# Whole 128-row blocks, loads by step and a new order of VectorE's steps in the last layer of a two-layer kernel

### What is the reference?

```python
def fp4_quant_dequant(x):                       # BLOCK = 16
    xb = x.reshape(shape[:-1] + (shape[-1] // BLOCK, BLOCK))
    scale = jnp.max(jnp.abs(xb), axis=-1, keepdims=True) / 6.0
    scale = jnp.maximum(scale, jnp.float32(1e-12))
    xn = xb / scale
    idx = jnp.searchsorted(_MID, jnp.abs(xn))
    q = _GRID[idx] * jnp.sign(xn) * scale
    return q.reshape(shape)

def fp4_linear(x, w):
    return jnp.einsum('bsk,nk->bsn', fp4_quant_dequant(x), fp4_quant_dequant(w))

gate = fp4_linear(x, w_gate)                    # x: 4096 rows of 256; w_gate, w_up: 704 x 256
y = fp4_linear(x, w_up)
h = jax.nn.silu(gate) * y                       # 704 wide
return fp4_linear(h, w_down)                    # 256 x 704

x = _layernorm(x + _L0_attn_ref(x, ...), axis=-1)
x = _layernorm(x + _L0_ffn_ref(x, ...), axis=-1)
x = _layernorm(x + _L1_attn_ref(x, ...), axis=-1)
x = _layernorm(x + _L1_ffn_ref(x, ...), axis=-1)
```

### Which lines change?

- The block of 64 is made whole: `hq` gets 64 more columns that GpSimd sets to zero once, as it does the 64 missing rows of `wdnT`. All transposes of h and all down matmuls are then 128 rows by 128, and ScalarE copies the last two blocks in one instruction.
- The rows of the second norm are loaded, and normed, by step (the tiles g, g + 8, g + 16, g + 24) in place of four tiles of one batch, and `enter(0)` waits for seven of the eight groups, `direct` for the eighth.
- In VectorE's turn the seven steps on h come with only steps 0 to 2 on x and the statistics of tile `i + 4` between them; the addition of the down product, steps 3 to 6 on x and the output's statistics follow them.

```diff
--- before.py
+++ after.py
@@ -88,7 +88,6 @@
         x1_steps = x1_rows[0:DUMMY, 0:D].rearrange("(b j p) d -> p b j d", p=P, j=TB)
         x2_steps = x2_rows[0:DUMMY, :].rearrange("(b j p) d -> p b j d", p=P, j=TB)
         p1_tiles = x1_rows[0:DUMMY, D:D + E].rearrange("(i p) d -> p i d", p=P)
-        x2_tiles = x2_rows[0:DUMMY, :].rearrange("(i p) d -> p i d", p=P)
 
 
         W1_CUR = 2 * KT * H
@@ -241,7 +240,8 @@
         qx = [carve(W1, at, D) for _ in range(2)]
         qxT = [carve(W1, at, KT, P) for _ in range(2)]
         silu = carve(W1, at, FI)
-        hq = [carve(W1, at, FI) for _ in range(2)]
+        hq_wide = [carve(W1, at, FT * P) for _ in range(2)]
+        hq = [v[:, 0:FI] for v in hq_wide]
         hqT = carve(W1, at, FT, P)
 
         hq_w, hq_m = [[carve(W1, at, FI) for _ in range(2)] for _ in range(2)]
@@ -448,7 +448,7 @@
             sp.wait_ge(s("scattered0"), 16 * (SLOT_TILES // 2 + 1))
             sp.wait_ge(s("scattered1"), 16 * (SLOT_TILES // 2))
             for g in range(NT // 4):
-                sp.dma_start(X[:, 4 * g:4 * g + 4, :], x2_tiles[:, 4 * g:4 * g + 4, :]).then_inc(s(f"x_in{g}"), 16)
+                sp.dma_start(X4[:, :, g, :], x2_steps[:, :, g, :]).then_inc(s(f"x_in{g}"), 16)
             for n in range(1, BATCHES):
                 load_in(n)
             with sp.Fori(0, NT) as i:
@@ -558,9 +558,15 @@
                 if t + 1 < SLOT_TILES:
                     scatter_rows(t + 1, 1 - t % 2)
                 hand_over(t, t % 2, 16 * (t // 2 + 1))
+            nc.gpsimd.memset(wdnT[FLAST:P, FT - 1, :], 0.0).then_inc(s("pool_step"), 1)
+            pool.wait_ge(s("pool_step"), 4)
+            pool.wait_ge(s("wqT_ready"), 3 * KT)
+            for k in range(2):
+                nc.gpsimd.memset(hq_wide[k][:, FI:FT * P], 0.0).then_inc(s("pool_step"), 1)
+                pool.wait_ge(s("pool_step"), 5 + k)
             pool.wait_ge(s(f"gathered{SLOT_TILES % XRING}"), 16 * (ROUNDS + 1))
             for g in range(NT // 4):
-                roots(g, "ln2_var", "ln2_root", lambda v: v[:, 4 * g:4 * g + 4])
+                roots(g, "ln2_var", "ln2_root", lambda v: step_rows(v, g))
 
 
             steps = {"n": 0, "base": 0}
@@ -838,7 +844,7 @@
                 nc.scalar.copy(wdnT[0:FLAST, FT - 1, k * P:(k + 1) * P], src[0:FLAST, FT - 1, :]).then_inc(s("wqT_ready"), 1)
 
             for g in range(NT // 4):
-                ln_apply(g, "ln2_root", "x2_ready", range(4 * g, 4 * g + LN2_ACT[g]))
+                ln_apply(g, "ln2_root", "x2_ready", range(g, g + TB * LN2_ACT[g], TB))
 
             for n in range(BATCHES):
                 for m in range(SHIFTS + 1):
@@ -865,16 +871,14 @@
                 act.wait_ge(s("down_done"), i + 1)
                 nc.scalar.copy(hqT[:, 0:4, :].rearrange("p k n -> p (k n)"), bank(6)).then_inc(s("hqT_ready"), 1)
                 act.wait_ge(s("hq_transposed"), 2 * i + 2)
-                nc.scalar.copy(hqT[:, 4, :], bank(7)[:, 0:P])
-                nc.scalar.copy(hqT[0:FLAST, FT - 1, :], bank(7)[0:FLAST, P:2 * P]).then_inc(s("hqT_ready"), 1)
+                nc.scalar.copy(hqT[:, 4:FT, :].rearrange("p k n -> p (k n)"), bank(7)[:, 0:2 * P]).then_inc(s("hqT_ready"), 1)
 
             def h_evac_last(i):
                 act.wait_ge(s("hq_transposed"), 2 * i + 1)
                 act.wait_ge(s("down_done"), i + 1)
                 nc.scalar.copy(hqT[:, 0:3, :].rearrange("p k n -> p (k n)"), bank(6)[:, 0:3 * P]).then_inc(s("hqT_ready"), 1)
                 act.wait_ge(s("hq_transposed"), 2 * i + 2)
-                nc.scalar.copy(hqT[:, 3:5, :].rearrange("p k n -> p (k n)"), bank(7)[:, 0:2 * P])
-                nc.scalar.copy(hqT[0:FLAST, FT - 1, :], bank(7)[0:FLAST, 2 * P:3 * P]).then_inc(s("hqT_ready"), 1)
+                nc.scalar.copy(hqT[:, 3:FT, :].rearrange("p k n -> p (k n)"), bank(7)[:, 0:3 * P]).then_inc(s("hqT_ready"), 1)
 
             def rows(i):
                 return Xf[:, bass.ds(i * D, D)] if not isinstance(i, int) else Xf[:, i * D:(i + 1) * D]
@@ -1229,9 +1233,11 @@
             pe.wait_ge(s("wqT_ready"), n)
             pe.wait_ge(s("x2_ready"), NT // 8)
             stay_busy(22, bank(7))
-            pe.wait_ge(s("x2_ready"), NT // 4)
-            pe.wait_ge(s("x2_ready_too"), 5)
+            pe.wait_ge(s("x2_ready"), CARRY)
+            pe.wait_ge(s("x2_ready_too"), sum(n < B for n in LN2_ACT[:CARRY]))
             enter(0)
+            pe.wait_ge(s("x2_ready"), TB)
+            pe.wait_ge(s("x2_ready_too"), sum(n < B for n in LN2_ACT))
             for b in range(BATCHES):
                 if b == 0:
                     direct(0, 0, 1)
@@ -1280,9 +1286,8 @@
                     if r == 4:
 
                         pe.wait_ge(s("qxT_ready"), min(i + 3, NT) if isinstance(i, int) else i + 3)
-                    w = P if r < FT - 1 else FLAST
-                    last = nc.tensor.transpose(psum[3].rearrange("p a n -> p (a n)")[0:w, P * r:P * r + P],
-                                               hq[k][:, P * r:P * r + w], ident[:, :])
+                    last = nc.tensor.transpose(psum[3].rearrange("p a n -> p (a n)")[:, P * r:P * r + P],
+                                               hq_wide[k][:, P * r:P * r + P], ident[:, :])
                     if r in (3, FT - 1):
                         last.then_inc(s("hq_transposed"), 1)
 
@@ -1292,9 +1297,8 @@
                         pe.wait_ge(s("hq_ready"), i + 1)
                     elif r == 3:
                         pe.wait_ge(s("hq_last"), 1)
-                    w = P if r < FT - 1 else FLAST
-                    last = nc.tensor.transpose(bank(6 + r // 3)[0:w, P * (r % 3):P * (r % 3) + P],
-                                               hq[k][:, P * r:P * r + w], ident[:, :])
+                    last = nc.tensor.transpose(bank(6 + r // 3)[:, P * (r % 3):P * (r % 3) + P],
+                                               hq_wide[k][:, P * r:P * r + P], ident[:, :])
                     if r % 3 == 2:
                         last.then_inc(s("hq_transposed"), 1)
 
@@ -1306,8 +1310,7 @@
                             pe.wait_ge(s("down_read"), i - 1)
                     elif r == (3 if isinstance(i, int) and i == NT - 1 else 4):
                         pe.wait_ge(s("hqT_ready"), 2 * i + 2)
-                    w = P if r < FT - 1 else FLAST
-                    last = nc.tensor.matmul(bank(4 + k)[:, 0:D], hqT[0:w, r, :], wdnT[0:w, r, :],
+                    last = nc.tensor.matmul(bank(4 + k)[:, 0:D], hqT[:, r, :], wdnT[:, r, :],
                                             start=(r == 0), stop=(r == FT - 1))
                 last.then_inc(s("down_done"), 1)
 
@@ -1325,6 +1328,7 @@
 
             stay_busy(32, bank(1))
             pe.wait_ge(s("wqT_ready"), n)
+            pe.wait_ge(s("pool_step"), 6)
             pe.wait_ge(s("conv_read"), 4 * BATCHES + 1)
             qx_cols(0, 0)
             gate_up(0, 0)
@@ -1650,11 +1654,11 @@
 
             def ln2_in(g):
                 dve.wait_ge(s(f"x_in{g}"), 32)
-                ln_var(range(4 * g, 4 * g + 4), lambda v: v[:, 4 * g:4 * g + 4], "ln2_var")
+                ln_var(range(g, NT, TB), lambda v: step_rows(v, g), "ln2_var")
 
             def ln2_apply(g):
                 dve.wait_ge(s("ln2_root"), g + 1)
-                for i in range(4 * g + LN2_ACT[g], 4 * g + 4):
+                for i in range(g + TB * LN2_ACT[g], NT, TB):
                     last = V.tensor_scalar(X[:, i, :], X[:, i, :], mv[:, i, 0:1], rstd[:, i:i + 1], ALU.subtract, ALU.mult)
                 if LN2_ACT[g] < 4:
                     last.then_inc(s("x2_ready_too"), 1)
@@ -1765,25 +1769,27 @@
             def tile(i, k, ahead=4, behind=True):
 
                 h_product(i, k)
-                nh = nx = nv = 0
-                if ahead > 3:
-                    v = in_var(i + 4, k)
-                    nv = variance_step(0, nv, *v)
+                nh = nx = nv = no = 0
                 dve.wait_ge(s("h_mul"), i + 1)
-                h, x = h_blocks(i, k), x_blocks(i + 3, 1 - k) if ahead > 2 else None
+                h = h_blocks(i, k)
                 for j in range(7):
-
                     nh = blocks_step(j, nh, *h)
-                    if x:
+                    if j == 0 and ahead > 2:
+                        x = x_blocks(i + 3, 1 - k)
+                    if j < 3 and ahead > 2:
                         nx = blocks_step(j, nx, *x)
-                    if ahead > 3 and j < 2:
-                        nv = variance_step(j + 1, nv, *v)
-                    if behind and j == 2:
-                        add_down(i - 2, k)
-                    if behind and j == 3:
-                        v = out_var(i - 2, k)
-                    if behind and 3 <= j < 6:
+                    if j == 3 and ahead > 3:
+                        v = in_var(i + 4, k)
+                    if 3 <= j < 6 and ahead > 3:
                         nv = variance_step(j - 3, nv, *v)
+                if behind:
+                    add_down(i - 2, k)
```

(6 more changed lines are left out.)

### Where does the old version spend its time?

How to read it: one execution, slowest core, us unless ns; L and a number is a source line. 1 busy time by engine, 2 the same in 40 slices (tenths; PEclk the granted TensorE clock), 3 DMA queues, 4 the chain that set the end, 5 groups by cost and what they waited for, 6 DMA issues and landing times.

```text
span 1024.1 us, 22145 instructions
## 1 busy us (share of the span) xinstructions
PE 963.6 (94%) x6230; PEld 810.2 (79%) x6231; DVE 627.9 (61%) x1819; ACT 427.5 (42%) x1144; POOL 469.8 (46%) x623
## 2 busy tenths in 40 slices
PE   6788889999999999999999999579999999999996
PEld 4436889999999999999999999469776666666664
DVE  6988715555554545454025445341698899999985
ACT  7754634343444444443434343363223333333332
POOL 1032034343434334444343443330268888888873
PEclk9998999999999999999999999879999999999998
DMA  5059855686879889996977755550000000000000
GB/s 176 13 177 359 250 167 161 200 204 198 232 231 258 237 244 270 289 255 191 266 234 208 229 161 153 148 115 2 1 1 17 15 15 15 15 15 15 15 15 26
DMA packets 126029, 148.38 MB, mean 145 GB/s; under 512 B 52560, under 2 KB 104604, under 8 KB 125344
## 3 DMA queue, kind: packets, MB, share of 16 engines
q1 hardware_dynamic: 111288, 128.67, 40.2%
q0 software_dynamic: 13680, 19.05, 9.8%
q10 hardware_dynamic: 1016, 0.14, 0.1%
HBM read 120.19 MB, written 31.84 MB: 148 GB/s over the span
## 4 chain that ended last, share of the span: by engine, by line
PE 82%; DVE 9%; ACT 3%; issue 2%; DMA 1%; POOL 1%; ACTq 0%; POOLq 0%; DVEq 0%; SPq 0%
PE bank L1104 25%; PE bank L1114 24%; PE bank L1272 14%; PE bank L1310 8%; PE bank L1284 2%; DVE W L1371 2%; PE bank L1134 1%; PE bank L1214 1%; PE bank L1203 1%; PE bank L1222 1%; PE bank L930 1%; DMA x_rows<-X,scatter_ids 1%; PE bank L1193 1%; PE bank L1259 1%; PE bank L996 1%
## 5 line engine op out<-in xcount | busy, mean ns | idle before, releaser
L1104 PEld LDWEIGHTS bank<-X,W 128*128 128x128 f32 x2272 | 266.2, 193 | 5.6 <-issue 1.4
L1104 PE MATMUL bank<-X,W 128*128 128x128 f32 x2272 | 267.0, 276 | 1.3 <-ACT X L801 1.2
L1114 PE MATMUL bank<-W,X 128*128 x1136 | 257.0, 379 | 0.7 <-DVE X L1606 0.7
L1114 PEld LDWEIGHTS bank<-W,X 128*128 128x128 f32 x1136 | 210.3, 190 | 26.8 <-issue 1.1
L532 POOL DMA_INDIRECT x_rows<-X,scatter_ids x71 | 114.5, 1613 | 250.8 <-ACT X L806 108.6
L793 ACT ACTIVATE X<-bank,b1T 128x128 f32<-128x128 f32 x568 | 162.2, 369 | 92.0 <-PE bank L1104 90.8
L1606 DVE TENSOR_TENSOR X<-bank,X 128x256 f32<-128x256 f32 x71 | 30.1, 425 | 261.1 <-PE bank L1114 261.1
L1272 PE MATMUL bank<-W 128*128 128x352 f32 x512 | 157.0, 460 | 0.9 <-ACT W L854 0.9
L1595 DVE SCALAR_TENSOR_TENSOR W<-kac,W 128x64 f32<-128x64 f32 x511 | 145.8, 285 | 16.5
L1272 PEld LDWEIGHTS bank<-W 128*128 128x128 f32 x512 | 94.8, 190 | 48.8 <-ACT W L854 1.4
L806 ACT ACTIVATE X<-X 128x256 f32<-128x256 f32 x71 | 36.1, 509 | 204.9 <-DVE X L1606 204.9
(11 more groups left out here) (251 smaller groups left out, 1142.1 us busy)
## 6 DMA issues: line engine op xcount, KB each, us to landing
W<-in_L_ffn_w SPq DMA_DIRECT2D x79, 1024.0 KB, 11.9
x_rows<-X SPq DMA_DIRECT2D x16, 512.0 KB, 8.5
X<-in_L_attn_x SPq DMA_DIRECT2D x8, 512.0 KB, 8.8
t_rows<-k_rows SPq DMA_DIRECT2D x4, 1024.0 KB, 9.0
R<-t_rows SPq DMA_DIRECT2D x4, 1024.0 KB
X<-x_rows SPq DMA_DIRECT2D x8, 512.0 KB, 7.5
out<-X SPq DMA_DIRECT2D x32, 128.0 KB, 1.7
v_rows<-W SPq DMA_DIRECT2D x3, 1024.0 KB, 10.5
```

The lines of the kernel that those rows point to most:

```text
L1104: last = nc.tensor.matmul(bank(2 + 2 * k + hb)[:, P * q:P * q + P], w1_cur[k][:, kt, (4 * hb + q) * P:(4 * hb + q + 1) * P], xgT[k][:, kt, ...
L1114: last = nc.tensor.matmul(bank(6)[:, 0:D], hT[k][:, q, :], W2[:, bass.ds(e * (HT * D) + q * D, D)], start=(q == 0), stop=(q == HT - 1))
```

### How long did it take before?

| what | value |
|---|---|
| median of three runs | 1028.25 us |
| the profiled execution's own time | 1026.3 us |
| its span | 1024.1 us |
| granted TensorE clock, mean over the span | 0.979 |
| PE busy | 963.6 us (94%) |
| VectorE (DVE) busy | 627.9 us (61%) |
| POOL busy | 469.8 us (46%) |
| 780 to 980 us, PE busy | 200.0 of 200 us |
| 780 to 980 us, DVE busy | 182.5 of 200 us |
| 780 to 980 us, POOL busy | 165.4 of 200 us |

### What happened to the run time?

The edit cost 5.9% of the run time.

The changed kernel takes 1087.52 us (median of five runs, 1085.7 to 1089.43) against 1028.25 us: the ratio is 1.0586, 95% interval 1.0566 to 1.0607. The profiled execution took 1085.7 us, its span is 1083.9 us.

The account below looks back on a forecast made before the run. The prediction took TensorE at about 8.25 us or VectorE as the bound: a turn of 8.3 us against 8.55 over some 28 turns gives 7 us, the layer's ends under 1 us; 1020.5 us, range 1016.5 to 1025.5.

Parts of the forecast that it names:

- TensorE gives back 0.3 us a turn with whole blocks: Last layer, down matmuls to next transposes: 2.88 us pass, six whole blocks need 2.55, so 0.3 us a turn is saved.
- without the new order it would just wait for POOL: Last layer's turn: with VectorE's old order kept, TensorE would only wait for POOL, whose work on h precedes the transposes.
- The new order makes the way to POOL's start on h 1 us shorter: Last layer, product into h to POOL's start on h (7.7 us): moving VectorE's other steps behind h leaves 1 us less.
- half of it lost if the root comes late: Last layer: half of the 1 us saved ahead of POOL is lost if the root POOL takes first comes late.
- VectorE's turn is 7.92 us of work and 0.3 to 0.4 us lost between dependent steps, 8.3 us in all: Last layer: VectorE fills 7.92 us, plus 0.3 to 0.4 for lost fillers between dependent steps; turn 8.3 us against 8.55.
- At worst VectorE's turn needs 8.7 us, 1032.5 us in all: Last layer: VectorE's rearranged turn becomes the bound, 28 turns lose 0.15 us each; chance of slower 0.05.
- The norm by steps brings about nothing: Ahead of the convolution: enter(0) starts when the dummy matmuls end (671.99 + 7.70), and these don't change; gain about nothing.

### Why was the prediction wrong?

The prediction was 1020.5 us, range 1016.5 to 1025.5, and faster with a chance of 0.88. The kernel took 1087.5 us. The sign was wrong.

The main cause: two steps of rounding x on VectorE, the mask of the exponent and the maximum (256 columns each), moved behind the steps on h, now run while POOL makes its two instructions that end the rounding of h, and each is held until the POOL instruction that it meets is over. They take 1.659 and 1.429 us in place of 0.279 each, 2.5 us a turn. VectorE becomes the bound, and a turn goes from 8.55 to 10.83 us, about 27 times. With all steps on x back between the steps on h these two took 0.28 us again and the kernel 1038.4 us; with the whole old order, 1025.6 us.

Point by point, with each step of the prediction in a few words:

- TensorE gives back 0.3 us a turn with whole blocks, but without the new order it would just wait for POOL. Both held. With whole blocks and only the addition of the down product and the output's statistics late, in the turns in which nothing held them, the transposes started 2.60 us after the down matmuls, against 2.88 us before and 2.55 us estimated. With whole blocks and the old order the transposes waited for POOL, 0.50 us of idle in their weight load; the turn was 8.52 us and the time 0.9984 of before (0.9967 to 1.0001). The 0.33 us ahead of the transposes was put down to the 64-row block, though its row names POOL as what ended it; the reading stands, as with whole blocks they start 0.05 us after POOL's end, and before about 0.3 us after it.
- The new order makes the way to POOL's start on h 1 us shorter, half of it lost if the root comes late. This held in kind. In the changed kernel VectorE's last step on h ends 6.0 us after the product into h, 7.6 us before; but POOL still has the root of tile `i + 4` to finish, and starts on h 6.98 us after the product (855.63 to 862.61), against 7.72 us before. So 1.6 us were gained and 0.9 us of them lost. The rest bought nothing, as VectorE was by then the bound.
- VectorE's turn is 7.92 us of work and 0.3 to 0.4 us lost between dependent steps, 8.3 us in all. This is the step that failed. The durations of the moved steps were taken from where they stood before, as if a step cost the same wherever it is put; the sum had no term for waiting behind POOL. That term is 2.5 us a turn. Taken out of the measured turn it leaves 10.83 - 2.53 = 8.30 us, an estimate that agrees with the rest of the sum.
- At worst VectorE's turn needs 8.7 us, 1032.5 us in all. That VectorE's new turn would become the bound was named as the way to end slower, but without the wait for POOL in it: a loss of 0.15 us a turn was foreseen, and it was 2.28 us.
- The norm by steps brings about nothing, as the dummy matmuls ahead of the convolution don't change. The result held as far as can be told, the reason didn't: they took 6.75 us in place of 7.70, and the convolution started 0.6 us sooner. The first product into h started at 740.35 in place of 740.94 us, but among the profiles of the other five kernels with this same norm it lies between 738.86 and 743.37 us, so the 0.6 us say nothing.

The sign was there to be read in the kernel before. POOL's two instructions on h, 3.2 us of an 8.55 us turn, lay beside VectorE's product, statistics and maximum over blocks, each with at most one operand in SBUF. And traces of the effect stood in the same timeline. VectorE's step on the 44 block maxima of h, started under POOL's 256 wide subtraction, took 0.425 us on average, and 0.19 us in the tail; in the changed kernel, where no such instruction of POOL lies over it, it takes 0.176 us. POOL's scaling of a 128x1 column took 0.71 us beside VectorE's 704 wide steps and 0.27 us in the tail, where nothing ran beside it.

The change has a second, smaller loss. It also moved the statistics of tile i + 4 from the start of the turn to steps 3 to 5 on h. POOL takes the root of that variance before it starts on h. With the steps on x put back and these statistics still late, POOL started on h 7.9 to 8.1 us after the product, the turn was 9.02 us in the mean and the kernel took 1038.4 us; with the statistics early again POOL started after 6.7 to 6.8 us, the turn was 8.45 us and the kernel took 1022.1 us (0.9952 of before, 0.9935 to 0.9968). So the gain that was forecast exists in part, with whole blocks and with only the addition and the output's statistics late; it is half a per cent. The old order with whole blocks stood at 0.9984 (0.9967 to 1.0001), so what the late addition and statistics add to it is small and not cleanly told apart. The turn then is 8.45 and not 8.3 us: every second one lasts 8.27 us, near the forecast, and the others 8.63. Why they alternate stays open.

With the steps on x late, but the addition and the output's statistics in their old place, the kernel took 1057.9 us. There the mask and the maximum slipped in ahead of POOL and the last step on x, an addition of two tensors, was caught, 1.776 us in place of 0.410. So the loss isn't a sum of fixed parts: it depends on which step meets POOL.

### What carries over to other kernels?

Before VectorE's steps are reordered, write down for each one whether it reads two SBUF operands or is a step with one SBUF operand and a constant (the mask and the maximum here), and where POOL is busy in the turn: such a step started under a POOL instruction lasts until that instruction ends (1.659 us in place of 0.279), while one with an operand in PSUM, a reduction or statistics does not (0.888, 0.886 and 0.417 us in the kernel before, where they lie beside POOL's work on h; 0.884, 0.885 and 0.420 in the changed one). Free places under POOL's long instructions belong to the latter. And when a chain is shortened, look at what the next engine does first (here a root in front of h): its input must come early too, or the shorter chain only waits.

### What did the runs show of the hardware?

- A 256 wide step of 0.28 us and one of 0.41 us both become about as long as the POOL instruction they meet: 1.66 and 1.78 us against 1.67 and 1.72 us. The step with one operand ends 0.15 us after POOL's instruction, those with two about 0.28 us after it (864.22 against 863.94 us for the 0.41 us addition). A second operand that is only one column, repeated, counts as a second operand: 1.789 us.
- Two such steps, with only a 0.17 us instruction of the statistics between them, each wait once. POOL's second instruction got in ahead of VectorE's second step: POOL's product with the scale starts at 853.72, and VectorE's maximum at 853.83.
- It goes both ways. POOL's power on a 128x1 column takes 0.55 us beside VectorE's maximum over blocks and 1.11 us when it starts 0.19 us after VectorE's 704 wide addition of 0.89 us. And in the kernel before POOL's subtraction on h, which starts while a 0.41 us addition of two SBUF operands still runs on VectorE, takes 1.79 us; where nothing precedes it, in the tail, 1.67 us.
- TensorE now idles in each turn, and in some of them its granted clock falls: 0.95 in the mean of 780 to 980 us, where it was 1.00 before. The windows of the changed kernel around one such turn (us, PE busy, PEld busy, DVE busy, ACT busy, POOL busy, PEclk, DMA share, GB/s):

```profile
864.00:866.40 2.40, 0.60 (x6) 0.61 (x6) 2.35 (x5) 0.00 (x0) 1.66 (x2) 1.00 0.00 0
866.40:870.30 3.90, 3.90 (x11) 2.28 (x10) 3.47 (x8) 1.33 (x3) 2.12 (x4) 0.56 0.00 0
870.30:873.00 2.70, 2.70 (x11) 1.70 (x10) 2.69 (x8) 0.77 (x2) 1.04 (x1) 1.00 0.14 49
```

TensorE was busy 0.60 of 2.40 us, and in the next 3.90 us was granted 0.56, mostly the lower of its two levels (1.2 of 2.4 GHz), and the gate and up products took 6.59 us in place of 4.90. It cost nothing that shows here: that turn, from the product at 866.59 to the next at 877.30, was 10.71 us, no longer than the others (10.7 and 11.0); VectorE set its length.
